# Counting graph edges with one joint one-hot of source tile and target, in a graph-attention kernel on one core

## The chip, the cores and the metric

The kernel runs on one core of a Trainium2 chip (trn2). The metric is the device time of one execution in microseconds. The kernel before takes 2675.08 us, the median of 3 runs (2672.85 to 2681.23). In the text, PE is TensorE, DVE is VectorE, ACT is ScalarE, POOL is GpSimd and SP is SyncE, whose queue issues most of the transfers.

## The reference, cut to what matters

1250 nodes with 512 features pass four blocks of graph attention and a small MLP, and then one relational layer. The graph has 21250 edges (source, target), sorted by target, and an edge can occur several times.

```
cond = silu(emb(noise) @ f_w1 + f_b1) @ f_w2 + f_b2          # per node, 16 numbers
for i in range(4):
    y = layernorm(x) * (1 + cond @ s1_w[i] + s1_b[i]) + cond @ b1_w[i] + b1_b[i]
    scores[e] = q[src[e]] . k[dst[e]]                        # 4 heads
    out = segment softmax over the edges of each source, times v[dst]
    x = x + out @ wo + bo
    ... a second conditional layernorm and an MLP ...
out = layernorm(h + relational layer(h, edge types, edge weights) + bias)
```

The kernel does not gather edges in the attention. It holds a dense 1250 x 1250 matrix of biases, log(count of the edge source -> target), or about minus infinity where there is no edge, and adds it to dense scores. The change is in how that matrix is made, and in what is computed around it before the first block.

## The kernel before, in words

**Prologue.** SP loads the edge columns (line 325), then the noise inputs, then 40 small pieces of the conditional weights and biases into `wf`, and only then, where `chunk_mm` is set, writes two rows of smallest and largest targets to DRAM (line 365) and reads them back broadcast (369, 370). DVE casts the edge lists, PE transposes them, and `ed` then holds for each of 168 chunks of 128 edges the source, target, type and weight of each edge, one edge to a partition. DVE then makes the noise embedding (lines 1059 to 1073), ACT its sine (617), PE `emb @ f_w1` (741, the line of the helper `mm`), ACT the exponential (619). DVE makes the table of windows (1081 to 1120): for each of the 10 windows of 125 targets, the first chunk, and the number of units of 4 chunks. SP brings that table through DRAM to `tabc`, from which every engine reads its loop bounds. DVE goes on with the conditional vector (1123 to 1127: `ez + 1`, a reciprocal, the product `hh`, then PE's `f_w2 @ hh`, then `ct`). POOL splits the conditional weights `wf` into three bf16 parts `wsp` (520 and 522) and, once `ct` is there, splits `ct` into `csp` (527 and 529). After that POOL gathers the relation coefficients by 168 indirect DMAs (534 to 542), which nothing needs before the last layer.

**Windows.** The counts are made window by window, `w` = 0 to 9. For each chunk DVE writes two bf16 one-hot tiles: `OS` (128 x 1250, which node is the source of this edge, line 1138) and `OD` (128 x 125, which target of the window, line 1139). PE multiplies ten pieces of `OS`, each 128 x 125 and each loaded as weights, with `OD` as the moving operand, into three PSUM banks; two sets of three banks alternate. Three matmuls by zeros open and three close each window. There are four `OS`/`OD` buffers, and the semaphore `oh_used` gives them back. After a window ACT takes relu(count - 1) and ln(1 + that) into `lnt` (627, 629), and DVE writes `Lb` (arena) from the counts (1146: a large negative number where the count is 0) and adds the scaled logarithm (1149). DVE does `bias(w - 1)` behind `onehots(w)`, and waits at its end for its own last write before it reads the three table entries (1131 to 1133) for the next window.

**Behind the windows.** The semaphore `bias_done` releases PE for the first layernorm (from 275.0 us), and then come the four blocks and the relational layer. SP has by then loaded x and written the weight parts to DRAM and read them back (384 to 396). None of this is changed, except that SP waits for `csp_ready` and writes `condS` (381) behind the weight parts instead of ahead of x.

Of the kernel before, what the change touches and what calls it, by code (L numbers as in the profile page):

```python
# [7 lines left out]
BF16 = mybir.dt.bfloat16  # L8
F16 = mybir.dt.float16
# [6 lines left out]
P = 128  # L16
# [5 lines left out]
NEG = -1.0e30  # L22
PAD_DST = 2047
# [14 lines left out]
def graph_kernel(nc, A, out):  # L38
# [21 lines left out]
    CW, CU = NT, 4  # L60
# [15 lines left out]
    with ExitStack() as ctx:  # L76
# [88 lines left out]
        eps = small[:, 0:1]  # L165
        one, mone = small[:, 1:2], small[:, 2:3]
# [76 lines left out]
        OD = work[:, CU * N // 2:CU * N // 2 + CU * P // 2].bitcast(BF16).rearrange("p (b n) -> p b n", b=CU)  # L243
# [28 lines left out]
        oh_ready oh_used cnt_done cnt_relu cnt_neg cnt_ln bias_done x_in memset_done  # L272
# [50 lines left out]
        def _(sp):  # L323
# [154 lines left out]
        def _(pool):  # L478
# [11 lines left out]
            ch(pool.memset(eps, 1e-5))  # L490
            ch(pool.memset(one, 1.0))
# [25 lines left out]

            pool.wait_ge(s["wf_in"], 16 * NB * 10)
            for a in range(3):
                ch(pool.tensor_copy(wsp[:, a], wf))  # L520
                if a < 2:
                    ch(pool.tensor_tensor(wf, wf, wsp[:, a], ALU.subtract))
            pool.sem_inc(s["wsp_ready"], 1)

            pool.wait_ge(s["ct_ready"], 1)
            for a in range(3):
                ch(pool.tensor_copy(csp[:, a], ct if a == 0 else cr))
                if a < 2:
                    ch(pool.tensor_tensor(cr, ct if a == 0 else cr, csp[:, a], ALU.subtract))
            pool.sem_inc(s["csp_ready"], 1)  # L530
# [82 lines left out]
        def _(act):  # L613
            act.sem_inc(s["proj_ev"], 1)

            act.wait_ge(s["cond_emb"], 1)
            act.activation(emb, ph, ACT.Sin).then_inc(s["cond_emb"], 1)
            act.wait_ge(s["cond_h1"], 1)
            act.activation(ez, ps_s[0:CD, 0:N], ACT.Exp, bias=nb1, scale=-1.0).then_inc(s["cond_e"], 1)

            act.sem_inc(s["cnt_relu"], 2)
            with act.Fori(0, CW // 2) as wp:
                for b in range(2):
                    w = 2 * wp + b
                    act.wait_ge(s["cnt_done"], w + 1)
                    act.wait_ge(s["dve_cnt"], w + 1)
                    act.activation(lnt[:, b], counts(b), ACT.Relu, bias=mone[0:TR]).then_inc(s["cnt_relu"], 1)
                    act.wait_ge(s["cnt_relu"], w + 3)
# [837 lines left out]
```

## Time and profile before

| what | value |
|---|---|
| median of 3 runs | 2675.08 us (2672.85 to 2681.23) |
| the profiled execution's own time | 2676.25 us |
| its span in the trace | 2674.4 us |
| mean granted TensorE clock | 0.958 of 2.4 GHz |
| busy time PE, PE weight loads | 2365.0 us (88%), 1821.1 us (68%) |
| busy time DVE, ACT, POOL | 1232.4, 697.9, 466.9 us |
| start of the first window's one-hots | 70.66 us |
| last write of `Lb` ends | 274.9 us |

The span begins at 0 with the first instruction. Where a row says `[0.35 <-PE ps L741]`, the engine sat idle for 0.35 us before the instruction and was released by the PE instruction of line 741 that writes `ps`; `<-issue` means that it waited for nothing that the profile shows, such as the engine's own sequencer. `PE` are matmuls, `PEld` weight loads, `SPq` is an issue by SP. Buffer numbers are left out of names, so `hbuf` holds the one-hots, `arena` the bias matrix and `lnt`'s neighbours, `ps` all of PSUM.

### The profile page before, as it was taken

How to read it: one execution, taken by the hardware profiler on the slowest of the kernel's cores; microseconds unless marked ns; L12 is line 12 of the kernel's file. 1: busy time of each engine (PE TensorE's matmuls, PEld its weight loads, DVE VectorE, ACT ScalarE, POOL GpSimd, SP SyncE). 2: the span in 40 equal slices, each digit the busy share in tenths (PEclk: the TensorE clock that was granted, in tenths of full speed). 3: DMA queues.
4: the chain of work that ended last, by engine and by line, in shares of the span. 5: the costliest groups of instructions: out<-in, count | busy, mean ns of one | idle time of the engine just before them, and what ended most of it. 6: DMA issues, size and time to landing. Idle time of an engine off the chain costs nothing. (4 is left out here: it accounts for less than half of the span.)

```text
span 2674.4 us, 37861 instructions
## 1 busy us (share of the span) xinstructions
PE 2365.0 (88%) x12852; PEld 1821.1 (68%) x12853; DVE 1232.4 (46%) x2585; ACT 697.9 (26%) x1015; POOL 466.9 (17%) x504
## 2 busy tenths in 40 slices
PE   1778599999989999998999998999999588899898
PEld 0677388886568888557888765888865455555564
DVE  7888644334543333555333455433345343443342
ACT  0111244442124444113444411444421000000000
POOL 5556550000000000000000000000000344443441
PEclk9988699999999999999999998999999799999999
DMA  1211010012000003000000300000051333433331
GB/s 23 85 28 29 3 15 12 12 45 67 20 25 12 4 12 99 19 22 21 12 12 0 108 16 25 13 12 12 30 176 42 116 106 102 114 105 87 98 116 43
DMA packets 84557, 126.72 MB, mean 47 GB/s; under 512 B 20233, under 2 KB 45867, under 8 KB 84249
## 3 DMA queue, kind: packets, MB, share of 16 engines
q1 hardware_dynamic: 63033, 71.78, 9.1%
q0 software_dynamic: 21376, 53.14, 7.5%
q8 instruction: 72, 1.18, 0.2%
q14 instruction: 76, 0.62, 0.1%
HBM read 109.10 MB, written 18.08 MB: 48 GB/s over the span
## 5 line engine op out<-in xcount | busy, mean ns | idle before, releaser
L741 PE MATMUL ps<-hbuf 128*125 128x125 bf16 (+2 forms) x5200 | 738.3, 299 | 129.7 <-DMA hbuf<-x_dram,idx 51.2
L741 PEld LDWEIGHTS ps<-hbuf 128*125 128x125 bf16 (+2 forms) x5200 | 653.8, 183 | 247.6 <-issue 101.3
L1264 DVE CUSTOM_DVE_ANT_0 hbuf<-ps,arena 125x1250 f32<-125x1250 f32 x160 | 233.4, 1459 | 335.2 <-PE ps L741 335.2
L658 ACT ACTIVATE hbuf<-hbuf,small 125x1250 f32<-125x1250 f32 x160 | 214.2, 1339 | 340.7 <-DVE small L1269 340.7
L549 POOL MEMSET arena<- 128x4608 f32 x1 | 3.9, 3940 | 1652.2 <-PE ps L741 1652.2
L741 PE MATMUL ps<-y_hi,w_hi 128*128 128x500 f32 (+1 forms) x576 | 213.5, 371 | 12.9 <-DVE y_lo L1193 10.7
L564 POOL DMA_INDIRECT hbuf<-x_dram,idx x200 | 191.3, 956 | 173.6 <-PE ps L741 117.5
L670 ACT ACTIVATE hbuf<-ps 125x1250 f32<-125x1250 f32 x160 | 194.6, 1216 | 45.3 <-PE ps L903 44.4
L741 PE MATMUL ps<-y_hi,w_lo 128*128 128x500 f32 (+1 forms) x576 | 205.6, 357 | 0.0
L741 PE MATMUL ps<-y_lo,w_hi 128*128 128x500 f32 (+1 forms) x576 | 205.6, 357 | 0.0
L903 PEld LDWEIGHTS ps<-ident,hbuf 125*125 125x125 f32 x1600 | 196.9, 188 | 6.7
L903 PE MATMUL ps<-ident,hbuf 125*125 125x125 f32 x1600 | 200.4, 272 | 0.0
L741 PE MATMUL ps<-arena,hbuf 128*125 128x512 f32 x384 | 182.9, 599 | 0.0
L538 POOL DMA_INDIRECT cfg<-in_L_gnn_w_comp,cfi x168 | 170.8, 1017 | 64.9 <-issue 47.6
L1372 DVE TENSOR_TENSOR hbuf<-hbuf,ps 128x512 f32 x120 | 82.6, 689 | 176.3 <-PE ps L741 166.8
L741 PE MATMUL ps<-hbuf,w 128*128 128x250 f32 x640 | 146.4, 388 | 11.9 <-ACT hbuf L609 11.9
L735 ACT ACTIVATE small<-small 125x1 f32<-125x1 f32 x10 | 3.0, 295 | 564.6 <-DVE small L1411 564.6
L741 PEld LDWEIGHTS ps<-hbuf,w 128*128 128x128 f32 x640 | 123.8, 196 | 34.9 <-ACT hbuf L609 20.1
L1239 DVE SCALAR_TENSOR_TENSOR qk_lo<-ps,bqk,qk_hi 128x500 fp32r<-128x500 f32 (+1 forms) x96 | 58.0, 646 | 194.1 <-ACT qk_hi L643 193.9
L741 PE MATMUL ps<-w,arena 128*125 128x512 f32 x320 | 145.3, 597 | 0.0
L741 PE MATMUL ps<-w,hbuf 128*125 128x512 f32 x320 | 143.9, 592 | 0.0
L741 PEld LDWEIGHTS ps<-y_hi,w_hi 128*128 128x128 f32 x576 | 110.7, 192 | 33.3 <-issue 12.2
(183 smaller groups left out, 2872.4 us busy)
## 6 DMA issues: line engine op xcount, KB each, us to landing
xs<-x_dram SPq DMA_DIRECT2D x4, 2500.0 KB
x_dram<-xs SPq DMA_DIRECT2D x40, 250.0 KB
w<-in_L_gnn_m_w SPq DMA_DIRECT2D x8, 1024.0 KB
arena<-in_L_gnn_bases SPq DMA_DIRECT2D x8, 1024.0 KB, 13.6
hbuf<-in_L_gnn_wq SPq DMA_DIRECT2D x16, 256.0 KB
hbuf<-in_L_gnn_wk SPq DMA_DIRECT2D x16, 256.0 KB
hbuf<-in_L_gnn_wv SPq DMA_DIRECT2D x16, 256.0 KB
w<-in_L_gnn_wo SPq DMA_DIRECT2D x4, 1024.0 KB
```

The costliest lines, as they stand in the source:

```text
L538: pool.indirect_dma_start(cfg[:, j, :], None, A["L1_gnn_w_comp"], bass.IndirectOffsetOnAxis(ap=cfi[:, j:j + 1], axis=0)).then_inc(s["cf_in ...
L549: pool.memset(YT[0], 0.0).then_inc(s["yt_zero"], 1)
L564: pool.indirect_dma_start(G[:, r, :], None, x1_dram, bass.IndirectOffsetOnAxis(ap=idx[:, q % 2, r:r + 1], axis=0)).then_inc(s["rg_in%d" % ...
L658: act.activation(S[0:TR, t % 2], S[0:TR, t % 2], ACT.Exp, bias=nmx[:, t:t + 1], scale=SCALE, accum_out=den[:, t:t + 1]).then_inc(s["exped" ...
L670: act.activation(PT[0:TR, q % 2, :, u * TR:(u + 1) * TR], ps_t3[0:TR, :, 0:TR], ACT.Copy).then_inc(s["pt_ready"], 1)
L735: act.activation(sd[:, 0:1], mv[:, 0, 1:2], ACT.Sqrt, bias=eps[0:TR]).then_inc(s["rg_std"], 1)
L741: return pe.matmul(o_, l_, r_, start=start, stop=stop)
L903: last = pe.transpose(ps_t3[0:TR, k, 0:TR], S[0:TR, t % 2, k * TR:(k + 1) * TR], ident[0:TR, 0:TR])
L1239: last = dve.scalar_tensor_tensor(qk_lo[:, m, c], src, bqk[:, m:m + 1], qk_hi[:, m, c].bitcast(F32), ALU.add, ALU.subtract)
L1264: dve.tensor_tensor_reduce(out=S[0:TR, t % 2], in0=ps_s[0:TR, 0:N], in1=Lb[:, t, :], scale=1.0, scalar=-3.0e38, op0=ALU.add, op1=ALU.max, ...
L1372: dve.tensor_tensor(to, to, bank(j % 4).rearrange("p (r n) -> p r n", n=WD), ALU.add).then_inc(s["rg_acc"], 1)
```

## The change

One joint one-hot takes the place of the two. For each edge a key is made once, `ekey` = 125 * (source's tile) + target - 125 * (target's tile) + 2048 * (target's tile). In window `w` the tile `OS` compares 0..1249 with `ekey - 2048 w`: it is 1 at column (source tile, target in the window), and only for edges of this window. The row of the source within its tile goes into `OA` (128 x 125), which is now PE's weights, with `OS` moving in pieces of 500, 500 and 250 columns: three matmuls to a chunk for ten. The counts come out in the same place. `OA` is made for a unit of four chunks at a time: ACT makes the first two (Abs of iota minus row, twice, then one Relu of 1 minus that), DVE the other two in one instruction, for which it waits until PE is through with the whole previous unit. The counts start from -0.5 instead of 0, so that DVE needs one instruction for `Lb` (min of count * 2^101 and the logarithm) instead of two; ACT has a third one, the scaling. All windows are written out, with constant `w`, instead of loops over pairs. DVE's order in the prologue is edge columns, keys, first weight subtraction, table of windows, second weight subtraction, noise embedding. The conditional vector is finished by DVE behind the one-hots of window 0, PE's part of it ahead of window 1, and `ct` is split by ACT and DVE behind `bias(0)`. ACT issues the 40 loads of `wf`; ACT casts and DVE subtracts, where POOL did both.

```diff
 sync:
-            sp.wait_ge(s["memset_done"], 2)
-            for i in range(NB): ... 40 loads of wf ...
...
-            sp.wait_ge(s["csp_ready"], 1)
-            for g, a in enumerate(COND_PART):
-                sp.dma_start(condS[g * KS:(g + 1) * KS, :], csp[:, a, :]).then_inc(s["condS_in"], 16)
             sp.wait_ge(s["wsp_ready"], 1)
             sp.dma_start(xs, x_r).then_inc(s["x_in"], 16)
...
+            sp.wait_ge(s["csp_ready"], 1)
+            for g, a in enumerate(COND_PART):
+                sp.dma_start(condS[g * KS:(g + 1) * KS, :], csp[:, a, :]).then_inc(s["condS_in"], 16)
             sp.wait_ge(s["wstack_out"], 16 * len(WEIGHT_PART) * (NB + 1))
 gpsimd:
+            ch(pool.memset(mhalf, -0.5))
+            ch(pool.memset(ones_b, 1.0))
+            ch(pool.memset(nhalf_b, -0.5 / P))
...
-            pool.wait_ge(s["wf_in"], 16 * NB * 10)
-            for a in range(3):
-                ch(pool.tensor_copy(wsp[:, a], wf))
-                if a < 2:
-                    ch(pool.tensor_tensor(wf, wf, wsp[:, a], ALU.subtract))
-            pool.sem_inc(s["wsp_ready"], 1)
-            pool.wait_ge(s["ct_ready"], 1)
-            for a in range(3):
-                ch(pool.tensor_copy(csp[:, a], ct if a == 0 else cr))
-                if a < 2:
-                    ch(pool.tensor_tensor(cr, ct if a == 0 else cr, csp[:, a], ALU.subtract))
-            pool.sem_inc(s["csp_ready"], 1)
 scalar:
+            act.wait_ge(s["memset_done"], 2)
+            for i in range(NB): ... the same 40 loads of wf, by act.dma_start ...
+            act.wait_ge(s["wf_in"], 16 * NB * 10)
+            act.wait_ge(s["iotas"], 1)
+            for a in range(3):
+                if a:
+                    act.wait_ge(s["wsp_sub"], a)
+                act.activation(wsp[:, a], wf, ACT.Copy).then_inc(s["wsp_cast"], 1)
+            def src_onehots(w):
+                first = entry(act, w, FIRST, CH)
+                u0 = entry(act, w, UNITS_BEFORE)
+                nu = entry(act, w, UNITS)
+                with act.Fori(0, nu) as k_:
+                    act.wait_ge(s["a_ready"], u0 + k_ + 1)
+                    for j in range(CA):
+                        c = nc.s_assert_within(first + CU * k_ + j, 0, CHP - 1)
+                        act.activation(AD[:, j, 0:TR], iota16[:, 0:TR], ACT.Abs, bias=enegr[:, ds(c, 1)]
+                                       ).then_inc(s["a_abs"], 1)
+                    act.wait_ge(s["a_abs"], CA * u0 + CA * k_ + CA)
+                    act.wait_ge(s["oh_used"], CU * u0 + CU * k_ + CA)
+                    act.activation(OA[:, 0:CA, 0:TR], AD[:, 0:CA, 0:TR], ACT.Relu, bias=one, scale=-1.0
+                                   ).then_inc(s["a_ready"], 1)
+            def log_counts(w):
+                b = w % 2
+                act.wait_ge(s["cnt_done"], w + 1)
+                act.wait_ge(s["dve_cnt"], w + 1)
+                act.activation(lnt[:, b], counts(b), ACT.Relu, bias=mhalf[0:TR]).then_inc(s["cnt_relu"], 1)
+                act.wait_ge(s["cnt_relu"], w + 3)
+                act.activation(lnt[:, b], lnt[:, b], ACT.Ln, bias=one[0:TR]).then_inc(s["cnt_log"], 1)
+                act.wait_ge(s["cnt_log"], w + 1)
+                act.activation(lnt[:, b], lnt[:, b], ACT.Copy, scale=1.0 / SCALE).then_inc(s["cnt_ln"], 1)
...
+            for w in range(CW):
+                src_onehots(w)
+                if w == 0:
+                    act.wait_ge(s["cond_h1"], 1)
+                    act.activation(ez, ps_t[0:CD, 0:N], ACT.Exp, bias=nb1, scale=-1.0).then_inc(s["cond_e"], 1)
+                if w:
+                    log_counts(w - 1)
+                if w == 1:
+                    ... three casts of ct and its remainders into csp, then csp_ready ...
+            log_counts(CW - 1)
 tensor:
+            for w in range(CW):
+                b2 = w % 2
+                u0 = entry(pe, w, UNITS_BEFORE)
+                nu = entry(pe, w, UNITS)
+                if w == 1:
+                    pe.wait_ge(s["cond_h"], 1)
+                    ... f_w2 @ hh, then cond_c ...
+                    pe.wait_ge(s["ct_ready"], 1)
+                pe.wait_ge(s["cnt_relu"], w + 1)
+                pe.wait_ge(s["dve_cnt"], w + 1)
+                for b in range(3):
+                    fill(bank(3 * b2 + b)[0:TR], True, False)
+                with pe.Fori(0, nu) as k_:
+                    for j in range(CU):
+                        pe.wait_ge(s["oh_ready"], CU * u0 + CU * k_ + j + 1)
+                        if j == 0:
+                            pe.wait_ge(s["a_ready"], u0 + k_ + 2)
+                        for b in range(3):
+                            tn = min(4, NT - 4 * b)
+                            last = mm(... [:, 0:tn, 0:TR], OA[:, j, 0:TR], OS[:, j, 4 * b * TR:(4 * b + tn) * TR], False, False)
+                        last.then_inc(s["oh_used"], 1)
 vector:
+            (keys, 7 instructions on 128 x 188 or 128 x 376)
+            split_further("wsp_cast", "wsp_sub", 0, wf, wf, wsp[:, 0])
+            windows_table()
+            split_further("wsp_cast", "wsp_sub", 1, wf, wf, wsp[:, 1])
             dve.wait_ge(s["cond_in"], 80)
             (noise embedding)
...
                 with dve.Fori(0, nu) as k_:
                     for j in range(CU):
                         c = nc.s_assert_within(first + CU * k_ + j, 0, CHP - 1)
+                        if j == CA:
+                            dve.wait_ge(s["oh_used"], CU * u0 + CU * k_ + CU)
+                            c2 = ...
+                            dve.tensor_tensor(OA[:, CA:CU, 0:TR], iota16 (two copies), erow_of[:, ds(c2, CU - CA)], ALU.is_equal)
                         dve.wait_ge(s["oh_used"], CU * u0 + CU * k_ + j + 1)
-                        dve.tensor_scalar(OS[:, j, :], iota16[:, 0:N], ed[:, 0, ds(c, 1)], None, ALU.is_equal)
-                        dve.tensor_scalar(OD[:, j, 0:TR], iota16[:, ds(w * TR, TR)], ed[:, 1, ds(c, 1)], None,
+                        dve.tensor_scalar(OS[:, j, :], iota16[:, 0:N], ekey[:, ds(c, 1)], -WSTEP * w, ALU.subtract,
                                           ALU.is_equal).then_inc(s["oh_ready"], 1)
+            def bias(w):
+                dve.wait_ge(s["cnt_ln"], w + 1)
+                dve.scalar_tensor_tensor(Lb[:, :, w * TR:(w + 1) * TR], counts(w % 2), BIG, lnt[:, w % 2],
+                                         ALU.mult, ALU.min).then_inc(s["dve_cnt"], 1)
+            for w in range(CW):
+                onehots(w)
+                if w == 0:
+                    (wait cond_e, ez + 1, reciprocal, hh, wait cond_c, ct)
+                if w:
+                    bias(w - 1)
+                if w == 1:
+                    split_further("csp_cast", "csp_sub", 0, ct, cr, csp[:, 0])
+                    split_further("csp_cast", "csp_sub", 1, cr, cr, csp[:, 1])
+            bias(CW - 1)
+            dve.wait_ge(s["dve_cnt"], CW + 2)
```

`split_further` waits for ACT's cast and subtracts it on DVE. `fill` opens or closes a bank as the zero matmuls did, with -0.5 in the opening one.

## Rows read from the trace of the kernel before

**Rows 1.** Busy time by stretch: us, busy (instructions) of PE, PEld, DVE, ACT, POOL, PEclk, DMA, GB/s
```profile
70.60:106.00 35.40, 30.47 (x395) 27.67 (x396) 32.18 (x80) 3.92 (x3) 22.39 (x21) 1.00 0.24 67
106.00:268.80 162.80, 127.17 (x1652) 117.22 (x1651) 129.77 (x337) 31.38 (x24) 93.26 (x102) 0.84 0.17 44
268.80:275.00 6.20, 1.66 (x19) 1.11 (x17) 5.83 (x5) 3.92 (x3) 3.99 (x4) 0.94 0.05 2
```

**Rows 2.** Groups of instructions by form, 70 to 275 us
```profile
L741 PE MATMUL ps<-hbuf 128*125 128x125 bf16 x2000 | 143.8, 241 | 32.2 <-DVE hbuf L1139 31.7
...
L1138 DVE TENSOR_SCALAR hbuf<-iota,ed 128x1250 bf16<-128x1250 f16 x200 | 109.7, 548 | 36.6 <-issue 31.4 <-PE ps L741 4.3
```

**Rows 3.** DVE's timeline within one window
```profile
178.05 0.55 DVE L1138 TENSOR_SCALAR hbuf<-iota,ed 128x1250 bf16<-128x1250 f16 x1 [0.35 <-PE ps L741]
...
179.06 0.55 DVE L1138 TENSOR_SCALAR hbuf<-iota,ed 128x1250 bf16<-128x1250 f16 x1
...
181.26 0.54 DVE L1138 TENSOR_SCALAR hbuf<-iota,ed 128x1250 bf16<-128x1250 f16 x1
181.72 0.25 DVE L1139 TENSOR_SCALAR hbuf<-iota,ed 128x125 bf16 x1
181.88 0.54 DVE L1138 TENSOR_SCALAR hbuf<-iota,ed 128x1250 bf16<-128x1250 f16 x1
```

**Rows 4.** Busy time in one early microsecond of that window, columns as in Rows 1
```profile
176.00:177.00 1.00, 1.00 (x12) 1.00 (x12) 0.96 (x5) 0.00 (x0) 0.70 (x2) 0.50 0.09 32
```

**Rows 5.** The timeline where that window ends and the next begins
```profile
187.60 1.44 DVE L1146 TENSOR_SCALAR arena<-ps 125x1250 f32 x1
...
189.15 1.46 DVE L1149 SCALAR_TENSOR_TENSOR arena<-hbuf,arena 125x1250 f32 x1
...
193.51 0.73 DVE L1138 TENSOR_SCALAR hbuf<-iota,ed 128x1250 bf16<-128x1250 f16 x1 [2.90 <-issue]
```

**Rows 6.** The timeline of the prologue, DVE, POOL and SP
```profile
22.48 0.79 SPq L365 DMA_DIRECT2D chunk_dram<-cmm  x2
...
26.53 7.08 POOL L522 TENSOR_TENSOR xs<-xs,w 68x3072 f32<-68x3072 f32 x1
27.79 6.48 DVE L1071 TENSOR_SCALAR arena<-arena,w 64x1250 f32<-64x1250 f32 x1
...
38.39 5.10 DVE L1085 TENSOR_SCALAR hbuf<-hbuf,tc_ 10x168 f32<-10x168 f32 x1
...
50.10 0.35 DVE L1104 TENSOR_SCALAR hbuf<-hbuf,tc_ 10x168 f32<-10x168 f32 x1 [0.15 <-DVE hbuf L1102]
...
53.12 0.80 DVE L1123 TENSOR_SCALAR arena<-arena 16x1250 f32<-16x1250 f32 x1
...
67.89 1.51 DVE L1127 TENSOR_SCALAR arena<-ps,w 16x1250 f32<-16x1250 f32 x1 [4.44 <-PE ps L741]
...
70.66 0.55 DVE L1138 TENSOR_SCALAR hbuf<-iota,ed 128x1250 bf16<-128x1250 f16 x1 [1.27 <-issue]
```

**Rows 7.** PE's timeline, window 1
```profile
94.15 12.92 PE L741 MATMUL ps<-hbuf 128*125 128x125 bf16 x200 [0.57 <-DVE hbuf L1139]
```

**Rows 8.** DVE's groups by form in the last layer
```profile
L1372 DVE TENSOR_TENSOR hbuf<-hbuf,ps 128x512 f32 x120 | 82.6, 689 | 176.3 <-PE ps L741 166.8 <-issue 5.4 <-DVE hbuf L1372 4.1
...
L1354 DVE TENSOR_TENSOR hbuf<-niota,w 128x64 f32<-128x64 f32 x50 | 11.2, 224 | 4.1
```

**Rows 9.** ACT's groups by form, 275 to 660 us
```profile
L678 ACT ACTIVATE rb<-ps 128x250 f32<-128x250 f32 x20 | 7.5, 375 | 25.9 <-PE ps L871 25.9
...
L633 ACT ACTIVATE small<-small 125x1 f32<-125x1 f32 x10 | 2.9, 286 | 4.7 <-DVE small L1176 4.7
```

**Rows 10.** ACT's timeline behind window 0
```profile
92.15 1.30 ACT L627 ACTIVATE hbuf<-ps,small 125x1250 f32<-125x1250 f32 x1 [46.05 <-PE ps L741]
93.47 1.28 ACT L629 ACT_TABLE_LOAD   x1
94.77 1.34 ACT L629 ACTIVATE hbuf<-hbuf,small 125x1250 f32<-125x1250 f32 x1
```

More of the change, by code:

```diff
@@ L22 @@
 NEG = -1.0e30
+BIG = 2.0 ** 101
+WSTEP = 2048.0
 PAD_DST = 2047
@@ L59, in graph_kernel @@
     HALF = CH // 2
-    CW, CU = NT, 4
+    CW, CU, CA = NT, 4, 2
     WD = P // BS
@@ L614, in _ @@
             act.sem_inc(s["proj_ev"], 1)
+            act.wait_ge(s["memset_done"], 2)
+            for i in range(NB):
+                for j, (w, b) in enumerate((("s1_w", "s1_b"), ("b1_w", "b1_b"), (None, "bo"), (None, "m_b2"),
+                                            ("s2_w", "s2_b"), ("b2_w", "b2_b"))):
+                    c = slice(j * D, (j + 1) * D)
+                    if w:
+                        act.dma_start(wf[i * KS:i * KS + CD, c], A["L0_gnn_" + w][i]).then_inc(s["wf_in"], 16)
+                    act.dma_start(wf[i * KS + CD:i * KS + KS, c], A["L0_gnn_" + b][i:i + 1]).then_inc(s["wf_in"], 16)
@@ L616, in _ @@
             act.wait_ge(s["cond_emb"], 1)
             act.activation(emb, ph, ACT.Sin).then_inc(s["cond_emb"], 1)
-            act.wait_ge(s["cond_h1"], 1)
-            act.activation(ez, ps_s[0:CD, 0:N], ACT.Exp, bias=nb1, scale=-1.0).then_inc(s["cond_e"], 1)
             act.sem_inc(s["cnt_relu"], 2)
[L622 to L628, printed above, removed]
-                    act.activation(lnt[:, b], lnt[:, b], ACT.Ln, bias=one[0:TR]).then_inc(s["cnt_ln"], 1)
+            act.sem_inc(s["a_ready"], 1)
@@ new lines, in _ @@
+            act.wait_ge(s["tab_in"], 16)
+            act.wait_ge(s["keys"], 1)
+            for w in range(CW):
[6 more added lines that the diff above has]
+                if w == 1:
+                    act.wait_ge(s["ct_ready"], 1)
+                    for a in range(3):
+                        if a:
+                            act.wait_ge(s["csp_sub"], a)
+                        act.activation(csp[:, a], ct if a == 0 else cr, ACT.Copy).then_inc(s["csp_cast"], 1)
+                    act.wait_ge(s["csp_cast"], 3)
+                    act.sem_inc(s["csp_ready"], 1)
@@ L757, in _ @@
             for c0, cn in CHUNKS:
[L758 removed]
+                last = mm(ps_t[0:CD, c0:c0 + cn], fw1, emb[:, c0:c0 + cn])
             last.then_inc(s["cond_h1"], 1)
[L761 to L766 removed]
@@ new lines, in fill @@
+            def fill(o_, start, stop):
+                return mm(o_, ones_b.broadcast_to([P, TR]), (nhalf_b if start else zeros[:, 0:1]).broadcast_to([P, 512]),
+                          start, stop)
+            pe.wait_ge(s["tab_in"], 16)
+            for w in range(CW):
[4 more added lines that the diff above has]
+                    pe.wait_ge(s["cond_h"], 1)
+                    for c0, cn in CHUNKS:
+                        last = mm(ps_t[0:CD, c0:c0 + cn], fw2, hh[:, c0:c0 + cn])
+                    last.then_inc(s["cond_c"], 1)
+                    pe.wait_ge(s["ct_ready"], 1)
[10 more added lines that the diff above has]
+                            tn = min(4, NT - 4 * b)
+                            last = mm(bank(3 * b2 + b)[0:TR].rearrange("p (t c) -> p t c", c=P)[:, 0:tn, 0:TR],
+                                      OA[:, j, 0:TR],
+                                      OS[:, j, 4 * b * TR:(4 * b + tn) * TR].rearrange("p (t c) -> p t c", c=TR),
+                                      False, False)
+                        last.then_inc(s["oh_used"], 1)
+                for b in range(3):
+                    last = fill(bank(3 * b2 + b)[0:TR], False, True)
+                last.then_inc(s["cnt_done"], 1)
@@ L1147, in bias @@
                 dve.wait_ge(s["cnt_ln"], w + 1)
-                dve.wait_ge(s["cnt_neg"], w + 3)
-                dve.scalar_tensor_tensor(Lw, lnt[:, b], 1.0 / SCALE, Lw, ALU.mult, ALU.add
-                                         ).then_inc(s["dve_cnt"], 1)
-                dve.wait_ge(s["dve_cnt"], w + 3)
-            onehots(0)
-            with dve.Fori(0, CW // 2 - 1) as wp:
-                for b in range(2):
-                    onehots(2 * wp + b + 1)
-                    bias(2 * wp + b, b)
```

184 lines of the change are left out of this document (86 added, 98 removed).

## The prediction, made before the change was run

> **What bounds the kernel now.** I read the busy time by stretch first, then the groups by form of the windows, then DVE's timeline through one window, then the prologue. From 275 us on (90% of the span) nothing is changed, so the sum is the shift of that point, the end of the last write of `Lb`. Ahead of it lie the prologue (to 70.66), windows 0 and 1 (to 106) and eight more rounds in 162.8 us, 20.3 us each [rows 1]. There are 2000 matmuls on one-hots and 200 wide one-hots in ten windows [rows 2], so each window has 20 chunks, five units.
>
> A round is paced by DVE. Where it waits for nothing, it goes from wide one-hot to wide one-hot in 0.62 us, of which 0.46 is the wide one and 0.16 the narrow one [rows 3]. Only in the first third does PE hold it up, at 1.01 us a chunk (178.05 to 179.06), where TensorE's granted clock is 0.50, its lower level of 1.2 GHz, after the idle stretch between windows [rows 3, 4]. 1250 columns at 1.2 GHz are 1.04 us, so weight loads hide behind matmuls; at 2.4 GHz a chunk is 0.52 us for PE. The one-hots then take 14.3 us of a round, the rest, 6.0 us, is 1.45 + 1.46 us of bias and 2.9 us in which DVE's sequencer reads table entries, only after the last write has ended [rows 5].
>
> **The prologue.** POOL's split runs beside DVE and stretches it: a 64x1250 instruction takes 6.48 us where a like one takes 0.80 later, a 10x168 one 5.10 where a like one takes 0.35 [rows 6]. Five lines are hit (1070 to 1072, 1085, 1086), with 24.5 us in all; at the undisturbed pace they are 6.6. So DVE gains 17.9 us. It pays for keys (seven instructions of 0.25 to 0.4, 2.5 us), two subtractions of 68x3072 (689 ns for 512 and 224 for 64 give 1.04 ns an element and 0.16 fixed, 3.3 us each [rows 8]) and about 2.7 us until the first cast is there. SP's write of the chunk minima moves from 22.48 to about 12, since the 40 loads are in ACT's queue (13 us at SP's pace: they are what SP does in the 13 us before 22.48, 0.33 each; bounds 0.3 and, by POOL's indirect ones, 1 us), and its read-back lands at 26, as DVE comes out of the first subtraction: nothing is lost or won there. The embedding is then ready at 53.1 - 17.9 + 11.8 = 47 us. Behind it come the sine (1.2) and PE's six matmuls (4.4 [rows 6], the wait of line 1127) and fill (1.5): PE's first chunk is at 54.9. POOL's casts off the path are worth nothing more; its gathers, started 62 us earlier, end long before the last layer either way.
>
> **A unit of four chunks.** DVE: four wide one-hots at 0.46 (the second arithmetic step in the same instruction I take at nothing: bounds 0 and double, 0.33 each), one 128x250 comparison, 0.42 us long by rows 8 (0.33 in pitch), and the loop's end 0.2: 2.37 us for 2.68 now. PE needs 2.1 at the high clock. ACT needs two Abs (0.38) and a Relu (0.49), between 0.29 for one column and, on PSUM, 0.375 for 250 [rows 9], with waits some 1.6: hidden. The new wait ahead of the third chunk, for PE to be through with the last unit, holds everything queued behind it on DVE, the wide one-hots 2 and 3; PE meanwhile has chunks 0 and 1, 1.04 us, against 0.1 + 0.33 + 0.54 + 0.1 until chunk 2 is there. That just fits at the high clock. At the low clock the first unit takes PE 4.2 us and costs DVE 1.7 us rather than 1.1. One window's one-hots: 5 x 2.37 - 0.2 + 1.7 = 13.3 us (14.3 now); bounds 11.7 (no low clock) and 21 (low throughout).
>
> **Between windows.** Behind the last one-hot DVE waits for ACT: ACT's last Relu ends 2.4 us before DVE's end, then come Relu, Ln and the scaling, 1.30 + 1.34 + 1.34 and gaps [rows 10], so DVE waits 1.7. Then one instruction of 1.46. The table entries are now read without waiting for its end; such a case is in the trace, behind `ct`: from the start of that instruction to the first one-hot are 2.77 us (67.89 to 70.66 [rows 6]). So 1.7 + 2.8 = 4.5 us for 6.0 now. A round is 13.3 + 4.5 = 17.8 us for 20.3, a gain of 2.5; ACT's own table reads end in the same time, and its first one-hots are ready half a microsecond before DVE's.
>
> **What is only moved.** The conditional vector (53.12 to 70.66, 17.5 us with the table reads [rows 6]) is as long as before, and still nothing goes on beside it: DVE does it between windows 0 and 1. The exponential waits for ACT to leave window 0 and needs a table load, ready 0.2 us after DVE's end. Window 0 ends at 54.9 + 12.4 = 67.3 (high clock likely, PE has just worked), so window 1's one-hots begin at 85.1, PE at 85.8 for 94.15 [rows 7]: 8.3 us won. Window 1 now starts after an idle stretch: 13.3 us, to 98.4, 7.7 ahead of 106. Behind it the log of window 0 has one table load (1.28), DVE waits 3.0, and the split of `ct`, hidden on POOL so far, is now on the path: casts of 1.24 on ACT and subtractions of 1.46 on DVE take turns, ACT is free after 9.9 us, reads its table entries (2.8) and makes its one-hots (1.25), and PE starts 13.9 us behind the window: 26.7 us for this round, 6.4 more than now. Then seven rounds at -2.5: -17.5. The tail is 7.1 us (two log chains in a row on ACT) for 6.2: +0.9. Sum: -7.7 + 6.4 - 17.5 + 0.9 = **-17.9 us**.
>
> The profiled execution's 2676.25 us becomes 2658.4; it stands 1.2 above the median of 2675.08, by which I forecast **2657 us**.
>
> On table switches row and rule differ. The row shows 1.30 us from the load's start to the next activation's [rows 10]. The Trainium skill ("ScalarE: Activation LUTs", What ACT_TABLE_LOAD costs) gives about 2.66 us for every switch, drain included. Two switches lie on the new path, so by that page the sum would be 2.7 us less of a gain, -15.2. The trace does not bear it out, and the row decides.
>
> **The rivals.** (A measurement of this kernel tells a change from none at about 0.3%, 8 us.)
> - *Windows start at the high clock*, since the idle stretch shrinks. For: window 1 now follows window 0 more closely than the others follow each other, and the whole stretch to 106 shows 1.00 [rows 1]. Against: five microseconds still lie between. Eight windows at 1.6 less: 2644. Chance 0.14.
> - *The table reads don't run ahead*: 8 rounds x 1.5, 2669. For: PE and ACT wait for each other there too. Chance 0.12.
> - *The hand-over of units is longer than counted*, 2.8 us (each wait 0.35, as DVE's wait for PE in rows 3): 50 units x 0.43, 2678. Chance 0.12.
> - *Slower: the clock stays at its lower level.* Now PE has ten weight loads and ten matmuls to a chunk, then three and three. If that is too little to be granted the high clock, every window is PE's: 20 x 1.04 + 0.5 = 21.3 us for 13.3, nine windows, +72: 2729. It decides from about 2.0 us a window on, that is if the low clock lasts over 4 more chunks. Against: in the stretch from 106 the mean is 0.84, and DVE-paced chunks keep it high [rows 1, 3]. Chance 0.06.
> - *ACT issues its 40 loads slowly.* DVE's first subtraction stands ahead of the table. At about 1 us each, the table is 25 us late: 2682. Chance 0.05.
> - *The joint one-hot loses its pace*, so that the change doesn't save DVE anything: 200 x 0.33 = 66, 2723. Chance 0.03.
>
> **How the numbers follow.** The forecast has 0.48, with a range of its own from 2649 to 2668. The range of 8 in 10, 2640 to 2684, reaches past the high-clock case (2644) below and past the hand-over and the slow loads (2682) above; the two cases at 2723 and over (0.09) and the far tails are left out. Faster by over 0.3% (below 2667): 0.44 + 0.14 + 0.05 = 0.63. Within it: 0.04 + 0.07 + 0.10 + 0.01 = 0.22. Slower: 0.15, with the tails of the hand-over and of slow loads.
>
> **What would show it.** In the new profile: `chunk_dram` issued near 12 us; lines of the embedding at 0.8 us each; window 0's first matmul at 55; window 1's at 86; wide one-hots at a pitch of 0.46 and units of 2.4 us; DVE idle 1.7 us behind ACT's scaling in each round; rounds of 17.8 us; the last write of `Lb` ending near 257; granted clock 0.50 in each window's first chunks and 1.00 behind. Wrong if rounds are over 19 us, if the clock stays at 0.50, or if anything behind the windows, whose profile should be as before, takes another time.

## The result, and the profile after

The kernel after takes **2659.9 us** (median of 5 runs, 2653.96 to 2661.94) where the kernel before takes 2677.19 beside it: a ratio of 0.9933, 95% interval 0.9918 to 0.9947. Later, on another chip, it took 2653.93 for 2679.54 (0.9916, 0.9893 to 0.9939). The forecast was 2657. The profiled execution's own time is 2660.6 us. The head of its page:

```profile
span 2658.8 us, 35582 instructions
...
PE 2357.6 (89%) x11452; PEld 1761.9 (66%) x11452; DVE 1195.1 (45%) x2436; ACT 770.8 (29%) x1173; POOL 438.3 (16%) x497
```

Busy time by stretch, with columns as in [rows 1]: window 0, window 1, what lies behind it, the next eight windows, the tail.

```profile
54.80:72.30 17.50, 17.03 (x64) 8.94 (x63) 11.87 (x25) 8.44 (x17) 9.29 (x11) 1.00 0.67 228
89.80:103.60 13.80, 13.26 (x59) 7.62 (x58) 12.10 (x25) 6.66 (x13) 7.41 (x9) 0.87 0.12 29
103.60:112.80 9.20, 2.23 (x11) 1.03 (x9) 4.26 (x3) 5.91 (x5) 6.62 (x7) 0.87 0.11 28
112.80:249.10 136.30, 113.77 (x518) 64.25 (x519) 106.18 (x207) 76.71 (x144) 77.02 (x87) 0.95 0.11 24
249.10:256.20 7.10, 1.53 (x9) 0.77 (x6) 2.92 (x2) 6.70 (x6) 5.08 (x6) 0.82 0.06 3
```

The eight windows that took 162.8 us with the stretches between them [rows 1] now take 136.3. Groups by form behind window 0 (89 to 257 us), the rows that answer to [rows 2]:

```profile
L783 PE MATMUL ps<-hbuf 128*125 128x500 bf16 x360 | 111.8, 408 | 17.0 <-ACT hbuf L636 8.1 <-DVE hbuf L1208 6.7
L1208 DVE TENSOR_SCALAR hbuf<-iota,hbuf 128x1250 bf16<-128x1250 f16 x180 | 94.1, 567 | 17.0 <-issue 11.7 <-PE ps L783 4.7
...
L636 ACT ACTIVATE hbuf<-hbuf,small 128x250 bf16<-128x250 f16 x44 | 22.3, 506 | 61.4 <-PE ps L783 60.0 <-ACT hbuf L632 1.4
L1203 DVE TENSOR_TENSOR hbuf<-iota,hbuf 128x250 bf16<-128x250 f16 x45 | 19.1, 425 | 7.2 <-PE ps L783 5.0 <-issue 0.3
```

L1208 is the joint one-hot, L1203 and L636 VectorE's and ScalarE's halves of `OA`. The instructions' sizes are those that the prediction put in (425 ns for L1203, 506 for L636). The prologue, as the timeline shows it ([rows 6] for before):

```profile
11.51 1.45 DVE L1146 CAST hbuf<-hbuf 84x768 f32<-84x768 int32 x1 [11.37 <-DMA hbuf<-in_edge_weight]
...
13.76 0.86 SPq L366 DMA_DIRECT2D chunk_dram<-cmm  x2
...
24.02 2.76 ACT L619 ACTIVATE w<-xs 68x3072 bf16<-68x3072 f32 x1 [3.67 <-DMA xs<-in_L_gnn_b_b]
26.82 3.35 DVE L1170 TENSOR_TENSOR xs<-xs,w 68x3072 f32<-68x3072 f32 x1 [6.70 <-ACT w L619]
...
30.61 0.44 DVE L1107 TENSOR_SCALAR hbuf<-hbuf,tc_ 10x168 f32<-10x168 f32 x1
...
45.54 4.43 DVE L1186 SCALAR_TENSOR_TENSOR arena<-arena 64x1250 f32<-64x1250 f32 x3
...
50.01 0.86 DVE L1187 TENSOR_SCALAR arena<-arena,w 64x1250 f32<-64x1250 f32 x1
...
54.82 1.06 DVE L1208 TENSOR_SCALAR hbuf<-iota,hbuf 128x1250 bf16<-128x1250 f16 x2 [2.93 <-issue]
...
57.57 1.54 PE L783 MATMUL ps<-small 128*125 128x512 bf16 x3
58.90 1.68 PE L783 MATMUL ps<-hbuf 128*125 128x500 bf16 x4
```

The stretched instructions are gone: the like of the 5.10 us one takes 0.44, that of the 6.48 us one 0.86. But VectorE stands idle for 6.70 us ahead of the first subtraction, since the last of the 40 loads lands only at 24.0 and ScalarE's first cast stands behind it. PE's first chunk is at 58.90, not at 54.9. Then a round's end (window 6 to 7), on VectorE, ScalarE and PE ([rows 5] for before):

```profile
195.82 1.28 ACT L644 ACTIVATE hbuf<-ps,small 125x1250 f32<-125x1250 f32 x1
...
197.13 1.34 ACT L646 ACTIVATE hbuf<-hbuf,small 125x1250 f32<-125x1250 f32 x1
197.40 0.99 DVE L1208 TENSOR_SCALAR hbuf<-iota,hbuf 128x1250 bf16<-128x1250 f16 x2
198.50 1.25 ACT L648 ACTIVATE hbuf<-hbuf 125x1250 f32<-125x1250 f32 x1
...
199.78 1.46 DVE L1214 SCALAR_TENSOR_TENSOR arena<-ps,hbuf 125x1250 f32<-125x1250 f32 x1 [1.39 <-ACT hbuf L648]
202.33 1.00 DVE L1208 TENSOR_SCALAR hbuf<-iota,hbuf 128x1250 bf16<-128x1250 f16 x2 [1.08 <-issue]
```

VectorE waits 1.39 us for ScalarE's scaling, writes `Lb`, and its next one-hot follows 1.08 us behind: 2.90 of reads before, 1.08 now. The last write of `Lb` starts at 254.65 and ends at 256.11, for 274.93 before: 18.8 us won. The span is only 15.6 us shorter. Behind `Lb` the same program took 3.2 us more in this pair of profiles; in the profiles of all runs that part takes 2392 to 2406 us, and two profiles of the kernel after itself give 2402.7 and 2395.4. Those 3.2 us are within what it varies.

### The profile page after: what moved, and what is told of

Same layout as the page of the kernel before. It is cut to its first block and busy times, and to the rows that moved or that the text cites. A ratio compares the mean times of both kernels' runs of the same rounds, so it can differ in the third digit from the quotient of the medians.

```text
span 2658.8 us, 35582 instructions
## 1 busy us (share of the span) xinstructions
PE 2357.6 (89%) x11452; PEld 1761.9 (66%) x11452; DVE 1195.1 (45%) x2436; ACT 770.8 (29%) x1173; POOL 438.3 (16%) x497
## 5 line engine op out<-in xcount | busy, mean ns | idle before, releaser
L783 PE MATMUL ps<-hbuf 125*128 125x250 f32 (+2 forms) x3800 | 727.0, 341 | 114.6 <-DMA hbuf<-x_dram,idx 50.4
L783 PEld LDWEIGHTS ps<-hbuf 125*128 125x128 f32 (+2 forms) x3800 | 590.6, 191 | 281.8 <-issue 123.2
L783 PE MATMUL ps<-y_hi,w_hi 128*128 128x500 f32 (+1 forms) x576 | 214.3, 372 | 14.3 <-DVE y_lo L1264 12.0
L783 PEld LDWEIGHTS ps<-y_hi,w_hi 128*128 128x128 f32 x576 | 111.2, 193 | 34.2 <-issue 13.4
## 6 DMA issues: line engine op xcount, KB each, us to landing
arena<-in_L_gnn_bases SPq DMA_DIRECT2D x8, 1024.0 KB, 13.4
```

The costliest lines, as they stand in the source:

```text
L783: return pe.matmul(o_, l_, r_, start=start, stop=stop)
```

## The experiments

"Round" is the mean of the last seven, from one end of one-hots to the next; "part behind" is from the last write of `Lb` to the end of the span. The ratio is to the kernel before on the same chip (2676.0 to 2679.5); medians of different chips are best compared by it, since the kernel after itself differs by 6 us between two of them.

| kernel | median us | ratio (95%) | window 1's one-hots end | round | last `Lb` ends | part behind |
|---|---|---|---|---|---|---|
| before | 2677.19 | 1 | 106.2 | 20.3 | 274.9 | 2399.5 |
| after | 2659.90 | 0.9933 (0.9918 to 0.9947) | 103.5 | 17.0 | 256.1 | 2402.7 |
| after, again | 2653.93 | 0.9916 (0.9893 to 0.9939) | 103.1 | 17.0 | 255.7 | 2395.4 |
| after + own wait | 2675.39 | 0.9994 (0.9980 to 1.0007) | 102.4 | 19.8 | 274.7 | 2397.5 |
| before - own wait | 2660.14 | 0.9935 (0.9912 to 0.9958) | 106.1 | 18.1 | 257.0 | 2402.9 |
| vector first | 2659.58 | 0.9923 (0.9906 to 0.9939) | 105.7 | 17.0 | 257.7 | 2405.9 |
| POOL splits | 2664.97 | 0.9949 (0.9933 to 0.9966) | 111.2 | 17.0 | 263.4 | 2393.0 |
| two one-hots | 2628.94 | 0.9817 (0.9800 to 0.9833) | 101.8 | 14.7 | 232.4 | 2393.1 |
| joint, VectorE alone | 2629.51 | 0.9822 (0.9798 to 0.9846) | 103.0 | 14.8 | 234.5 | 2396.3 |
| zeros behind and ahead | 2646.71 | 0.9884 (0.9858 to 0.9909) | 103.0 | 16.6 | 253.3 | 2393.8 |
| zeros behind | 2647.47 | 0.9888 (0.9865 to 0.9910) | 101.8 | 16.5 | 251.0 | 2396.4 |
| two one-hots, shorter vector | 2616.09 | 0.9779 (0.9759 to 0.9800) | 93.0 | 14.8 | 219.2 | 2392.9 |
| joint alone, shorter vector | 2614.83 | 0.9772 (0.9751 to 0.9793) | 92.4 | 14.9 | 219.1 | 2392.3 |

**1. The wait for the own last write, put back.**

```diff
+                dve.wait_ge(s["dve_cnt"], w + 3)      # at the end of bias(w)
```

> The changed kernel with one wait more: DVE waits for its own write of the bias to end before it reads the next window's table entries, as the kernel before did. Theory (the table reads run ahead under the bias write and this is worth the write's length): the gap from the end of the bias to the next one-hot grows from 1.1 to 2.6 us in each of 8 rounds, +12 us in all; up to +20 if the longer idle stretch lets more windows start at the low clock. Rival (PE or ACT isn't ready earlier anyway, so DVE's gap costs nothing): +0 to +3 us.

VectorE's timeline behind a window, to be read against the last two rows of the round's end above:

```profile
190.32 1.46 DVE L1214 SCALAR_TENSOR_TENSOR arena<-ps,hbuf 125x1250 f32<-125x1250 f32 x1 [1.38 <-ACT hbuf L648]
194.36 0.55 DVE L1208 TENSOR_SCALAR hbuf<-iota,hbuf 128x1250 bf16<-128x1250 f16 x1 [2.58 <-issue]
```

The next one-hot comes 4.04 us behind the bias's start for 2.55. That is 1.5 us of the 2.8 that a round grows; the rest is in the one-hots, 13.6 to 15.0 us for 12.3 to 14.3. The clock goes with them: in the first 5 us of these seven windows it is 0.50 to 0.69 here, where five of seven have 1.00 in the kernel after. With this wait nothing of the change's gain is left: everything else in it, taken together, nets to zero.

**2. The same wait, taken out of the kernel before.**

```diff
-                dve.wait_ge(s["dve_cnt"], w + 3)      # at the end of bias(w, b), in the loop
+            dve.wait_ge(s["dve_cnt"], CW + 2)         # once, behind the last bias
```

> The kernel before with one edit: VectorE's wait for its own last write behind each window's bias is taken out of the loop and stands once, behind the last window. If the missing wait is what the change gained (theory A), nine windows lose 1.5 to 1.8 us of table reads each: rounds of 18.5 us for 20.3, 12 to 16 us less, 2661 to 2665. If it needs the written-out windows and the one bias instruction too (theory B), the rounds stay above 19.5 and the time above 2670.

```profile
178.79 1.45 DVE L1146 TENSOR_SCALAR arena<-ps 125x1250 f32 x1
...
180.34 1.46 DVE L1149 SCALAR_TENSOR_TENSOR arena<-hbuf,arena 125x1250 f32 x1
...
183.22 0.55 DVE L1138 TENSOR_SCALAR hbuf<-iota,ed 128x1250 bf16<-128x1250 f16 x1 [1.42 <-issue]
```

The next one-hot starts 2.88 us behind L1149's start, for 4.36 in [rows 5]; the rest of each round's 2.2 us is in the one-hots, 12.8 to 14.3 us a window for 13.7 to 15.3. Here too the clock goes with them, 0.66 to 1.00 in the windows' first 5 us for 0.50 to 0.66. It took 2660.14 us, 19.4 less than the kernel before on the same chip, and its last write of `Lb` ends at 257.0: this one line, moved, gives all but 1 us of what the whole change gives up to there. The kernel after took 2653.93 on that chip; the rest of that difference lies in the part behind (2402.9 and 2395.4). Theory A's mechanism held, and its size was a little short (12 to 16 us expected, 18 to 19 measured).

**3. What the joint one-hot is worth.** First the two one-hots put back, all by VectorE, with ten matmuls and all else as after:

```diff
-                src_onehots(w)                        # scalar
-    three matmuls (OA as weights), and PE's wait for a_ready
+    ten matmuls (OS as weights, the target's one-hot moving), as before
-    VectorE's half of OA and its wait; OS from ekey
+                        dve.tensor_scalar(OS[:, j, :], iota16[:, 0:N], ed[:, 0, ds(c, 1)], None, ALU.is_equal)
+                        dve.tensor_scalar(OA[:, j, 0:TR], iota16[:, w * TR:(w + 1) * TR], ed[:, 1, ds(c, 1)], ...)
```

> The changed kernel with the joint one-hot undone alone: DVE writes a wide and a narrow one-hot per chunk again, PE does ten matmuls of 125 columns, ACT makes no one-hots; fill, logarithm, single bias instruction and prologue stay as changed. Theory A (the joint one-hot saves 0.1 us a unit but makes DVE wait 1.4 us a round for ACT, whose log chain stands behind its one-hots; here that wait is gone): rounds of 16.0 to 17.6 us for 17.0, total -5 to +5 us. Theory B (the joint one-hot is where the gain comes from): rounds of 18 to 19 us, total +9 to +18.

Up to the last `Lb` that is 23.7 us less than the kernel after, far more than either theory had. In the medians it is 31 us less than the first measurement of the kernel after and 25 less than the second, both on other chips. Second, the joint key and its three matmuls kept, with both tiles by VectorE:

```diff
-                src_onehots(w)                        # scalar, and PE's wait for a_ready
-    VectorE's half of OA (two chunks in one instruction) and its wait for the whole last unit
+                        dve.tensor_scalar(OA[:, j, 0:TR], iota16[:, 0:TR], erow_of[:, ds(c, 1)], None, ALU.is_equal)
```

> The kernel after, with the joint key and its three matmuls to a chunk kept, but both one-hots written by VectorE, chunk by chunk, as the kernel with two one-hots writes them; ScalarE makes none, and nothing waits for a whole unit. If what the joint one-hot costs is all in ScalarE's share and the hand-over of units (theory A), this is as the kernel with two one-hots: rounds of 14.5 us, one-hots 12.6 us at a pitch of 0.62 per chunk, no wait for ScalarE ahead of the bias instruction, a time of 2629 +-6 us. If the joint key with its second arithmetic step, or three wide matmuls instead of ten narrow ones, is what costs (theory B), it stays above 2645, with a wide one-hot's pitch over 0.5 us or with matmuls over 1.1 us a chunk. If three matmuls for ten let the clock fall more often (theory C), the granted clock shows 0.5 to 0.7 in more windows than with two one-hots and the time is 2635 to 2650.

2629.5, the same as two one-hots: the key's second arithmetic step and three matmuls for ten are worth nothing either way. The cost is in ScalarE's share and in what hangs on it. The round's end of that kernel:

```profile
182.80 0.53 DVE L1198 TENSOR_SCALAR hbuf<-iota,hbuf 128x1250 bf16<-128x1250 f16 x1
183.25 0.25 DVE L1200 TENSOR_SCALAR hbuf<-iota,hbuf 128x125 bf16<-128x125 f16 x1
183.42 1.45 DVE L1206 SCALAR_TENSOR_TENSOR arena<-ps,hbuf 125x1250 f32<-125x1250 f32 x1
184.14 0.81 PE L782 MATMUL ps<-zeros,small 128*125 128x512 bf16 x3
185.00 1.30 ACT L644 ACTIVATE hbuf<-ps,small 125x1250 f32<-125x1250 f32 x1 [10.77 <-PE ps L782]
...
185.28 0.55 DVE L1198 TENSOR_SCALAR hbuf<-iota,hbuf 128x1250 bf16<-128x1250 f16 x1 [0.42 <-issue]
```

ScalarE now makes the logarithm of a window as soon as it is closed (185.00, after 10.77 us of idling), not behind its one-hots of the next window. So the bias finds it done and waits for nothing (1.10 to 1.63 us a round in the kernel after), and the table reads run ahead of the last one-hots as well: 0.42 us until the next one-hot for 1.08. The one-hots themselves take 12.9 us a window for 13.0: a unit in the kernel after takes 2.55 us, this one's four chunks 4 x 0.62 = 2.48, so what `OA` in one instruction should save VectorE is not there. The kernel before had no longer unit either, where VectorE set the pace (four chunks, 2.54 us):

```profile
182.57 0.55 DVE L1138 TENSOR_SCALAR hbuf<-iota,ed 128x1250 bf16<-128x1250 f16 x1
...
185.11 0.55 DVE L1138 TENSOR_SCALAR hbuf<-iota,ed 128x1250 bf16<-128x1250 f16 x1
```

This edit also takes away the wait for a whole unit; it could only show in the one-hots, so by these numbers it costs about 0.1 us a round. A round gains 1.4 (the wait) + 0.7 (from the bias's start to the next one-hot, 1.86 for 2.55) + 0.1 = 2.2 us, which is the 17.0 - 14.8 of the table; seven of them are 15.5 us, and the round behind window 1 gives 5.4 (its wait for ScalarE was 2.66). The 6 us more in the part behind are within its spread. Whether ScalarE's logarithm ahead of its one-hots of the next window would keep the share without this price was not tried.

**4. The conditional vector ahead of window 0.**

```diff
-            exp behind onehots(0) on ACT; f_w2 @ hh ahead of window 1 on PE; the rest behind onehots(0) on DVE
+            the same, all ahead of window 0
```

> The changed kernel with the conditional vector (exponential, reciprocal, product, ct) put back ahead of window 0 on all three engines; the split of ct stays behind bias(0). Theory (the chain is only moved, nothing goes on beside it in either place): end of window 1's one-hots at 106 us instead of 103.5, total +0 to +4 us. Rival (having it between windows 0 and 1 hides part of it): +8 us or more.

2659.58, and window 1 ends 2.2 us later: moved, not hidden. Nothing goes on beside it in either place.

**5. POOL splits the weights again.**

```diff
-            ACT's three casts of wf, VectorE's two subtractions
+            POOL's three casts and two subtractions, as before; ACT still issues the loads
```

> The changed kernel with the weights' split back on POOL (casts and subtractions), loads still in ACT's queue; DVE loses its two subtractions and the wait for ACT's cast. Theory (POOL beside DVE stretches DVE's instructions): the table starts at about 27 us instead of 30, but instructions beside POOL's subtractions take several us, 14 to 18 us lost in all, first one-hot at 59 to 62 us for 54.8, total +4 to +8. Rival (no contention, DVE just has less to do): first one-hot at 48 us, total -6.

The timeline of POOL and VectorE in its table:

```profile
26.35 5.99 POOL L524 TENSOR_TENSOR xs<-xs,w 68x3072 f32<-68x3072 f32 x1
...
35.22 5.99 POOL L524 TENSOR_TENSOR xs<-xs,w 68x3072 f32<-68x3072 f32 x1
35.36 6.04 DVE L1108 SCALAR_TENSOR_TENSOR hbuf<-hbuf 10x168 f32<-10x168 f32 x1
41.27 2.74 POOL L522 CAST w<-xs 68x3072 bf16<-68x3072 f32 x1
41.43 0.32 DVE L1109 TENSOR_REDUCE tc_<-hbuf 10x1 f32<-10x168 f32 x1
...
41.95 2.16 DVE L1112 TENSOR_SCALAR hbuf<-hbuf 10x168 f32<-10x168 f32 x1
```

A 10x168 instruction that starts beside POOL's subtraction ends with it (35.36 + 6.04 = 41.40, POOL's 41.21), and one beside POOL's cast takes 2.16 us; a reduction beside the same cast keeps its 0.32. The windows start 8.2 us later, `Lb` ends 7.3 later, the median is 5 higher than the kernel after's first one, with intervals of the ratio that overlap. The windows' start missed what I expected (63.0 for 59 to 62). The Trainium skill ("Advanced Engine Details and Errata", Mode Summary) says that the second SBUF port of VectorE is shared with GpSimd, so that GpSimd's instructions and VectorE's two-port ones block each other. The trace agrees as far as it goes: some VectorE instructions end with POOL's and others aren't hit; which of them use both ports no view shows.

**6. The clock.** PE's idle stretch between windows filled with matmuls by zeros into a spare bank, first on both sides of it, then behind the window alone:

```diff
                 three fills
+                if w:                                 # first kernel only
+                    for _ in range(4): mm(bank(7)[0:TR], zeros[:, 0:TR], zeros[:, :], True, True)
                 the window's matmuls, three fills
+                if w < CW - 1:
+                    for _ in range(8): mm(bank(7)[0:TR], zeros[:, 0:TR], zeros[:, :], True, True)
```

> The kernel after, with eight more matmuls by zeros (128x512, into a bank that nothing uses yet) behind each window and four ahead of windows 1 to 9, so that TensorE's idle stretch between windows is cut. If the two windows with a granted clock of about 0.7 are slow for that idle stretch (theory A), all windows then take 12.3 to 12.9 us, rounds are 16.3 to 16.8 and the time falls by 3 to 8 us, to about 2655. If the clock has nothing to do with the stretch (theory B), windows with 0.7 remain and the time is the same or, by the matmuls of the opening (4 x 0.2 us a window, where TensorE is late), up to 7 us longer.

> The kernel after with only the eight matmuls by zeros behind each window and none ahead. The kernel with both took 2647, 13 less than the kernel after, of which its windows show 2.8. If the zeros work by the clock of the next window (theory A), half of the idle stretch being filled gives half or more of it: 2647 to 2655, and the windows with a granted clock of 0.7 are fewer. If the 10 us that the windows don't show are spread of the part behind them (theory B), 2655 to 2660, and the part behind the windows takes 2396 to 2403.

> The kernel after itself, again, beside the two others on one chip. Under either theory 2656 to 2662. Its part behind the windows took 2402.6 us in the profile so far; if that is spread (theory B), it differs now by some us, and if it is a property of this kernel (theory A), it is again over 2401.

Busy time by stretch of the kernel after, at the starts of four windows (PEclk is the third column from the end):

```profile
150.00:155.00 5.00, 4.20 (x14) 2.44 (x15) 3.35 (x7) 1.91 (x5) 1.18 (x3) 0.66 0.07 28
166.00:171.00 5.00, 2.96 (x14) 1.37 (x12) 3.60 (x6) 2.30 (x7) 0.73 (x2) 1.00 0.06 26
182.00:187.00 5.00, 2.81 (x13) 1.33 (x12) 2.80 (x4) 2.74 (x6) 0.48 (x2) 1.00 0.30 83
220.00:225.00 5.00, 4.81 (x19) 3.07 (x18) 3.44 (x7) 1.70 (x4) 3.78 (x5) 0.70 0.08 7
```

The windows with 0.66 and 0.70 have one-hots of 13.9 to 14.3 us, the five others from 130 us on 12.3 to 12.95. Which windows are slow is not fixed: the same program again has two as well, the first of them one window later. With the zeros on both sides:

```profile
150.00:155.00 5.00, 4.90 (x26) 3.12 (x25) 4.39 (x10) 2.18 (x7) 1.13 (x3) 1.00 0.07 28
167.00:172.00 5.00, 4.87 (x27) 3.10 (x26) 4.74 (x11) 2.32 (x6) 1.60 (x3) 1.00 0.06 26
220.00:225.00 5.00, 4.92 (x24) 2.69 (x24) 4.76 (x10) 2.25 (x7) 3.78 (x5) 1.00 0.07 3
```

These windows are at 1.00 from their starts (as is the whole of 120 to 240 us), and rounds fall by 0.4 to 0.5 us. So the idle stretch does set the clock of the next window, and in the seven rounds it costs this kernel 2.5 to 3.2 us. (The last `Lb` ends 2.4 and 4.7 us earlier, at 253.3 and 251.0 for 255.7, but the kernel with zeros behind alone was 0.9 us ahead at the end of window 0 already, before its first zeros.) Beside the kernel after on one chip the zeros gave 6.5 us (2653.93 to 2647.47), and the first kernel's 13 was beside a median from another chip: a miss of mine in the comparison. The 10 us that I wanted to explain are spread: the kernel after itself has 2402.7 and 2395.4 behind `Lb`, and beside the second of these the zeros have 2396.4.

**7. A faster version.** On top of the two kernels of experiment 3: ScalarE's silu for the exponential, sum, reciprocal and product; `f_w2 @ hh` ahead of window 0; the split of `ct` spread over windows 1, 3 and 5.

```diff
-                    act.activation(ez, ps_t[0:CD, 0:N], ACT.Exp, bias=nb1, scale=-1.0).then_inc(s["cond_e"], 1)
+                    act.activation(hh, ps_t[0:CD, 0:N], ACT.Silu, bias=fb1).then_inc(s["cond_h"], 1)
+                    act.wait_ge(s["cond_c"], 1)
+                    act.activation(ct[0:CD], ps_t[0:CD, 0:N], ACT.Identity, bias=fb2).then_inc(s["ct_ready"], 1)
-                if w == 1:                            # ACT's casts of ct
+                if w in (1, 3, 5):                    # one cast each; VectorE subtracts behind windows 2 and 4
-    (VectorE: ez + 1, reciprocal, hh, ct)
```

> The kernel with two one-hots and without the wait of VectorE for its own last write (2629), in which ScalarE's own silu replaces the exponential, the sum, the reciprocal and the product of the conditional vector, that vector's second product stands ahead of window 0 on TensorE and its bias add is ScalarE's, and the split of ct is spread over windows 1, 3 and 5 in place of behind window 1. Theory: the 17 us between windows 0 and 1 fall to 2 or 3, and the 6 us that the split adds behind window 1 to under 2. 2629 - 14 - 4 = 2611, give or take 6. Rival: ScalarE becomes late for the log of window 0 (two table loads more), so that window 2 waits for it, and no more than 10 us come: 2619 or above.

> The same three edits as in the run before, but on the joint key with both one-hots by VectorE and three matmuls to a chunk. If the joint key with VectorE alone is as fast as two one-hots (theory A), the time is that of the run before within 4 us, about 2611. If three matmuls for ten cost by the clock (theory C), it is 5 to 20 us above it.

2616.09 and 2614.83. Of the 18 us expected over experiment 3, 13 and 15 came: window 1's one-hots end 9 and 11 us earlier, for 14 expected, and the rest is in the split. The chain of 17 us between windows 0 and 1 is gone from VectorE, but part of it has come back inside window 0:

```profile
67.62 0.55 DVE L1202 TENSOR_SCALAR hbuf<-iota,hbuf 128x1250 bf16<-128x1250 f16 x1 [9.91 <-PE ps L785]
...
77.63 0.33 DVE L1204 TENSOR_SCALAR hbuf<-iota,hbuf 128x125 bf16<-128x125 f16 x1
78.60 0.81 PE L785 MATMUL ps<-zeros,small 128*125 128x512 bf16 x3
79.45 1.30 ACT L644 ACTIVATE hbuf<-ps,small 125x1250 f32<-125x1250 f32 x1 [13.18 <-PE ps L785]
79.73 0.55 DVE L1202 TENSOR_SCALAR hbuf<-iota,hbuf 128x1250 bf16<-128x1250 f16 x1 [1.77 <-PE ps L785]
```

PE has ScalarE's silu to wait for and `f_w2` to do ahead of window 0, so VectorE waits 9.91 us for PE with its buffers full, and the window's one-hots end at 78.0 for 72.2 in the same kernel without the three edits. So 5.7 us of the 15.5 won between the windows are given back. What is left between the windows is an idle 1.77 us, put down to PE, whose cause isn't shown. The faster one takes 61 us less than the kernel before and 39 to 45 less than the kernel after.

## Why the prediction was right, point by point

The time was right, but in part by luck: window 1 ended 5.1 us later than forecast and the seven rounds were 5.6 us shorter in all, two errors of different causes that cancel.

| term | forecast | measured |
|---|---|---|
| window 1's one-hots end | 98.4 | 103.5 |
| round behind window 1 | 26.7 | 26.6 |
| seven rounds | 7 x 17.8 = 124.6 | 119.0 |
| tail | 7.1 | 7.0 |
| last write of `Lb` ends | 256.8 | 256.1 |

- **The prologue** was too short. The embedding is ready at 51.9 us for 47, and the step that failed is "about 2.7 us until the first cast is there": it is 6.70. I let the cast start when the loads were issued; the last is issued at 18.7 and the cast released by a landing at 24.02, 5.3 us later. The edge columns came later too (11.51 for 10.66). PE's first chunk is only 4.0 us late, because my sum has a slip: 47 + 1.2 + 4.4 + 1.5 is 54.1 and not 54.9. That stretch took 7.0 us, as its terms say. The pace without POOL's split was as forecast: the five stretched lines take 6.9 us for 6.6.
- **Window 0** took 13.4 us from PE's first chunk to the last one-hot for 12.4. From its last one-hot to the next window's first are 17.55 us for 17.8, and the vector stood alone there, as said (experiment 4).
- **The round behind window 1**, with ScalarE and VectorE taking turns at `ct`, was right to 0.2 us. ScalarE's table load is there in this profile as well, at 102.21 us with the logarithm at 103.51, 1.30 behind. The Trainium skill ("ScalarE: Activation LUTs", What ACT_TABLE_LOAD costs) gives about 2.66 us for every switch. This trace again doesn't bear it out.
- **A round**: 17.0 for 17.8. The one-hots of the rounds took 13.0 us for 13.3, but not as I had it. A unit takes 2.55 us (L1203 at 189.32, 191.88, 194.42), not 2.37: two wide one-hots ahead of it take 1.03 us, two behind it with the loop's end 1.19, where I had 0.92 and 1.12. Against that, five of seven windows begin at the high clock where I had all begin at the low one. That rival, with 0.14, was right on the mechanism in five of seven and wrong on the time. The wait for ScalarE was 1.1 to 1.6 us for 1.7, the gap behind it 2.55 from the bias's start for 2.8.
- **The table reads run ahead**: right, and it is the whole gain (experiments 1 and 2). The rival that denied it is out by the 1.08 us row.
- **The joint one-hot** was the blind spot. I took VectorE's unit at 2.37 for 2.68 and called ScalarE's part "hidden". Neither number held: the unit is 2.55 us now, and it was 2.54 before, since the loop's end cost 0.06 there and not 0.2 (experiment 3). Where VectorE sets the pace, the joint one-hot saves it nothing. ScalarE's part was hidden inside the unit (its Relu, which I put at 0.49 us beside a row of 0.375, took 0.506); its price came at the window's end, as the wait for ScalarE's logarithm. I did write that wait down, as part of the new gap of 4.5 us against 6.0, but I never compared it with a kernel that has the missing wait and the one bias instruction but not ScalarE's share. The difference is 24 us up to the last `Lb` by experiment 3, in a part that the sum had as a gain.
- **The slower cases** did not occur: a load takes ScalarE's queue 0.27 to 0.32 us, the one-hot kept its pace, the clock was 0.95 over the eight windows.

## What to carry to other kernels

An engine that waits for its own last write ahead of register reads pays for both in turn; where nothing behind needs that write, the wait can go, and here one line was worth about as much as a rewrite of the stage. An idle engine is not free help: ask what it does at the stage's end, because a helper's share of the main loop makes its own chain late, and the engine that was relieved then waits for it. To judge a change of many parts, price each part against the version with the best other part, not against the kernel before: a sum that comes out right can hold a part with the wrong sign.

## What the runs showed of the hardware that I had not expected

- The reads of three table entries run ahead further than one instruction. Behind a bias that waits, the next one-hot is 2.55 us from the bias's start; where the bias waits for nothing it is 1.86 (183.42 to 185.28), so the reads, which take 2.6 by experiment 1, began with one-hots still at work. The Trainium skill ("Advanced Engine Details and Errata", Engine Queue Depths) gives VectorE a queue of 8 instructions. That would allow it; no run here measures the depth.
- Eight matmuls by zeros behind each window kept the granted clock at 1.00 in the last seven windows, where it had been 0.66 and 0.70 in two of them. Windows 1 and 2 stand behind longer idle stretches and begin at 0.75 and 0.50 even so (0.65 to 0.69 and 0.50 without zeros).
- PE's first four matmuls of 500 columns take 1.68 us at 58.90, 0.42 each, the pace of the lower level of 1.2 GHz, in a stretch whose granted clock is shown as 1.00. Window 0 is 1 us longer than forecast, and this is a likely part of it; why the pace and the clock shown differ stays open.
- The part behind the windows, whose program is the same, took 2392 to 2406 us in 13 profiles. What it hangs on stays open. All six kernels with rounds of 16.6 us or less lie at 2392 to 2396, the others at 2393 to 2406, so some of the 6 us that experiment 3 has there may be more than chance; it was not tried apart.
